# Spreading an attention layer over the feed-forward slots of a graph network kernel

## The chip, the cores and the metric

One NeuronCore of a Trainium2 chip runs the kernel. The metric is device time in microseconds (us) of one execution. The engines are TensorE (PE; its weight loads are PEld), VectorE (DVE), ScalarE (ACT) and GpSimd (POOL); SyncE (SP) and GpSimd issue DMAs. Each engine runs its own instructions in program order and waits on semaphores that other engines raise.

## What is computed

There are 16 graphs of 512 nodes with 256 features and an adjacency matrix each. Three layers (l = 0, 1, 2) attend over neighbours and then apply a feed-forward network. One last attention layer keeps the 16 largest weights of a row, and a layer norm with a skip connection closes each of the two parts.

```python
for l in range(3):
    scores = leaky(si[:, :, None] + sj[:, None, :] + attn_b[l])      # si, sj = x @ attn_w halves
    attn = softmax(where(adj or eye, scores, -inf))
    h = layernorm(x + attn @ x, g1[l], beta1[l])
    ff = gelu(h @ W1[l] + b1[l]) @ W2[l] + b2[l]                      # 256 -> 1024 -> 256
    x = layernorm(h + ff, g2[l], beta2[l])
x = layernorm(x_in + x)                                              # the skip
Wh = x @ W
e = leaky((Wh @ a1)[:, :, None] + (Wh @ a2)[:, None, :])
p = softmax(where(adj > 0, e, -9e15)); p = where(p < 16th largest, 0, p)
out = layernorm(x + elu(p @ Wh))
```

## The kernel before, in words

The 512 nodes of a graph ("batch") lie as four tiles of 128 partitions. All weights stay in SBUF, split into a high and a low fp32r half, so that each product of the feed-forward network takes three matmuls (high x high, high x low, low x high). `up(f)` makes hidden tile f of 8 (128 of 1024 hidden units, 6 matmuls of 512 columns), ScalarE applies gelu twice (`gh` rounded, `gf` full), VectorE subtracts (`gl`), and `down(f)` adds 12 matmuls of 256 columns into the banks `yb`.

Work is cut into slots; `slot(j)` names a layer and a batch. A round has four slots in the order layer 2, layer 1, layer 0, last attention layer, of four neighbouring batches; 19 rounds cover 16 batches, the first three and the last three partly. A step k runs the feed-forward network of slot k, with the attention of slot k+1 woven into its f = 0 to 7, and the dot products and the score row of slot k+2. A slot of the last layer has no feed-forward network. Each engine has its own `step`, written out in full, and its order is that of the code.

The attention of a slot runs: two dot products a tile on VectorE (`dots`, L632), turned into a row by `targets` on TensorE, copied to `small` and put through Prelu by ScalarE (`source_scores`, L485), masked with the row minimum by VectorE (`masked_scores`, L619), exponentials (L463), transposes of each tile (`turn`, L813), copies back (`copy_pT`, L470), `aggregate` (L827), then `attended` (L659) with the first normalisation into a tile `hid`, its transposes, and the split into `hTh` and `hTl`.

For the last layer, TensorE first transposes the features (`turn_features`, L884) and multiplies by W (`features`, L891) into `wh`; the dot products are taken on `wh`; after the exponentials VectorE cuts each tile to its 16 largest values (`cut`, L604: max, match_replace, max, compare and multiply); then turns, `aggregate` with `wh`, ELU and the last normalisation in `wh`.

GpSimd adds b2 to `hid` while the feed-forward network runs (L402 to L406), raises variances to the power -0.5 (`power`, L341), makes the masks (L378), loads adjacency and adds the network's input by DMA for the skip. In full rounds it also normalises the output of layers 2 and 0 (`normalise`, L365, `finish_norm`, L369); VectorE does it elsewhere (L713 to L720).

Of the kernel before, what the change touches and what calls it, by code (L numbers as in the profile page):

```python
# [5 lines left out]

B, N, D, F = 16, 512, 256, 1024
FFN_LAYERS = 3
LAST = FFN_LAYERS
LAYERS = FFN_LAYERS + 1
P = 128
# [7 lines left out]
STREAMS = LAYERS  # L26
ORDER = (2, 1, 0, 3)
ROUNDS = B + LAYERS - 1
SLOTS = ROUNDS * LAYERS
HIDDEN = 3  # L30
BODY = STREAMS * LAYERS
FIRST_STEP = -3
LOOP_FIRST = (LAYERS - 1) * LAYERS + 2
LOOP_COUNT = (SLOTS - LAYERS * (LAYERS - 1) - 2 - LOOP_FIRST) // BODY


def slot(j):

    if not 0 <= j < SLOTS:
        return None  # L40
    layer = ORDER[j % LAYERS]
    b = j // LAYERS - layer
    return (layer, b) if 0 <= b < B else None


def is_ffn(j):
    return slot(j) is not None and slot(j)[0] < FFN_LAYERS


def is_last(j):  # L50
    return slot(j) is not None and slot(j)[0] == LAST


def is_skip(j):
    return slot(j) is not None and slot(j)[0] == FFN_LAYERS - 1


def is_first(j):
    return slot(j) is not None and slot(j)[0] == 0


def is_any(j):
    return slot(j) is not None


def on_pool(j):


    return (is_skip(j) or is_first(j)) and LAYERS * (LAYERS - 1) <= j < SLOTS - LAYERS * (LAYERS - 1) - 2


def skip_on_dve(j):
    return is_skip(j) and not on_pool(j)


def before(kind, j):
    return sum(1 for m in range(max(0, min(j, SLOTS))) if kind(m))


def hidden(k, f):  # L80

    return (FT * before(is_ffn, k) + f) % HIDDEN


def dots_at(k):

    return (2, 3) if is_last(k + 1) else (6, 6) if is_last(k) else (3, 6)


def scores_at(k):  # L90

    return 4 if is_last(k + 1) else 6


class Step:


    def __init__(self, k, turn=None):  # L100
        self.k, self.turn = k, turn

    def count(self, kind, j, per, extra=0):


        c = per * before(kind, j) + extra
        if self.turn is None:
            return c
        return self.turn * (per * (before(kind, LOOP_FIRST + BODY) - before(kind, LOOP_FIRST))) + c

    def batch(self, j):
        b = slot(j)[1]
        return b if self.turn is None else self.turn * STREAMS + b


def run_steps(engine, step):
    for k in range(FIRST_STEP, SLOTS + 1):
        step(Step(k))


def gnn_kernel(nc, x, adj, attn_w, attn_b, W1, b1, W2, b2, g1, beta1, g2, beta2, W, a, out):
# [9 lines left out]
    with ctx:  # L131
# [9 lines left out]

# [7 lines left out]
        a_b = sb("a_b", [P, 2, D])  # L149
        b2_b = sb("b2_b", [P, FFN_LAYERS, D])  # L150
# [9 lines left out]


        feat = [sb(f"feat{q}", [P, NT, D]) for q in range(STREAMS)]
        mask = [sb(f"mask{q}", [P, NT, N], bf16) for q in range(STREAMS)]
        wh = sb("wh", [P, NT, D])

        prob = [sb(f"prob{i}", [P, NT, N]) for i in range(2)]
        small = sb("small", [P, N])
        hid = [sb(f"hid{i}", [P, NT, D]) for i in range(2)]
        hTh = sb("hTh", [P, DT, N], f32r)
        hTl = sb("hTl", [P, DT, N], f32r)  # L170

        gf = sb("gf", [P, 2, N])
        gh = sb("gh", [P, HIDDEN, N], f32r)
        gl = sb("gl", [P, 2, N], f32r)

# [3 lines left out]
        carrier = sb("carrier", [P, 3, NT])  # L179
        low = sb("low", [P, 2, NT])  # L180
        den = sb("den", [P, 2, NT])
        rden = sb("rden", [P, NT])
        top = sb("top", [P, 2, TOP])
# [5 lines left out]

# [4 lines left out]
        sj = tb[0]  # L194

        consts_loaded = sem("consts_loaded")
        ident_ready = sem("ident_ready")
        weights_in = [sem(f"weights_in{i}") for i in range(2)]
        weights_hi = sem("weights_hi")
        weights_lo = sem("weights_lo")  # L200
        x_loaded = sem("x_loaded")
        adj_loaded = sem("adj_loaded")
# [4 lines left out]
        hT_out = sem("hT_out")  # L207
        pT_out = sem("pT_out")
        agg_out = sem("agg_out")
        last_pT_out = sem("last_pT_out")  # L210
        last_agg_out = sem("last_agg_out")
        sj_out = sem("sj_out")
        up_out = sem("up_out")
        down_out = sem("down_out")
        xT_out = sem("xT_out")
        wh_out = sem("wh_out")

        hTh_done = sem("hTh_done")
        pT_copied = sem("pT_copied")
        last_pT_copied = sem("last_pT_copied")  # L220
        small_done = sem("small_done")
        exp_done = sem("exp_done")
        gelu_done = sem("gelu_done")
        xT_copied = sem("xT_copied")
        wh_copied = sem("wh_copied")
        elu_exp = sem("elu_exp")

        hTl_done = sem("hTl_done")
        gl_done = sem("gl_done")
        dots_done = sem("dots_done")  # L230
        masked_done = sem("masked_done")
        cut_done = sem("cut_done")
        elu_in = sem("elu_in")
        ab_read = sem("ab_read")
        last_ab_read = sem("last_ab_read")
        att_var = sem("att_var")
        att_norm = sem("att_norm")
# [3 lines left out]
        ffn_sum = sem("ffn_sum")  # L241
        ffn_var = sem("ffn_var")
        skip_var = sem("skip_var")
        skip_norm = sem("skip_norm")

        mask_made = sem("mask_made")
        diag_made = sem("diag_made")
        score_made = sem("score_made")
        plus_b2 = sem("plus_b2")
        att_rstd = sem("att_rstd")  # L250
        fin_rstd = sem("fin_rstd")
        ffn_rstd = sem("ffn_rstd")
        skip_rstd = sem("skip_rstd")
        pool_norm = sem("pool_norm")
        dve_norm = sem("dve_norm")
# [739 lines left out]
```

## Time and profile before

| what | us |
|---|---|
| three runs | 2361.78, 2366.39, 2368.82 (median 2366.39) |
| the profiled execution, its own time | 2363.72 |
| its span, first to last instruction | 2362.0 |
| busy in the span: PE, DVE, ACT, POOL | 1934.9, 1729.8, 1273.5, 827.2 |
| mean granted clock of TensorE | 0.941 of 2.4 GHz |

Busy time counts instructions, not waits. The chain of work that ended last passes through PE for 40% of the span, through DVE for 14%, through ACT for 10% and through POOL for 6%; for 23% of it the engine waited for nothing that the profile shows. DMA is not scarce: 47 MB were moved in all, 20 GB/s on the mean of the span.

### The profile page before, as it was taken

How to read it: one execution, taken by the hardware profiler on the slowest of the kernel's cores; microseconds unless marked ns; L12 is line 12 of the kernel's file. 1: busy time of each engine (PE TensorE's matmuls, PEld its weight loads, DVE VectorE, ACT ScalarE, POOL GpSimd, SP SyncE). 2: the span in 40 equal slices, each digit the busy share in tenths (PEclk: the TensorE clock that was granted, in tenths of full speed). 3: DMA queues.
4: the chain of work that ended last, by engine and by line, in shares of the span. 5: the costliest groups of instructions: out<-in, count | busy, mean ns of one | idle time of the engine just before them, and what ended most of it. 6: DMA issues, size and time to landing. Idle time of an engine off the chain costs nothing.

```text
span 2362.0 us, 32570 instructions
## 1 busy us (share of the span) xinstructions
PE 1934.9 (82%) x11008; PEld 1668.3 (71%) x11008; DVE 1729.8 (73%) x5060; ACT 1273.5 (54%) x2169; POOL 827.2 (35%) x700
## 2 busy tenths in 40 slices
PE   2587979888888988888898888889888898989653
PEld 1476868777777877777787777768777777867553
DVE  3456775877768687786868788686878868696765
ACT  2445555566465556646555664655566465555432
POOL 2212133343544334354433425344342534411110
PEclk9798989999999999999999999999999999999776
DMA  5100000001000100100010010101001010100010
GB/s 162 36 10 10 19 12 10 10 21 19 12 19 12 28 10 21 19 12 19 12 27 10 21 18 12 27 4 28 10 20 19 12 27 3 27 3 12 10 20 18
DMA packets 51718, 47.32 MB, mean 20 GB/s; under 512 B 13792, under 2 KB 49888, under 8 KB 51552
## 3 DMA queue, kind: packets, MB, share of 16 engines
q0 software_dynamic: 26112, 18.88, 5.8%
q1 hardware_dynamic: 25440, 26.36, 3.4%
q8 instruction: 88, 1.44, 0.2%
q14 instruction: 78, 0.64, 0.1%
HBM read 47.33 MB, written 8.39 MB: 24 GB/s over the span
## 4 chain that ended last, share of the span: by engine, by line
PE 40%; issue 23%; DVE 14%; ACT 10%; POOL 6%; POOLq 3%; DVEq 2%; DMA 1%; SPq 1%; ACTq 0%
PE yb L879 13%; PE fb L865 12%; PE ab L847 9%; PE tb L800 4%; DVE prob L651 3%; DVE hid L651 3%; POOL feat L367 3%; PE ab L896 2%; ACT L510 2%; ACT prob L467 1%; POOL feat L376 1%; ACT gh L510 1%; POOLq L375 1%; ACT gf L511 1%; DVE feat L600 1%
## 5 line engine op out<-in xcount | busy, mean ns | idle before, releaser
L693 DVE TENSOR_TENSOR gl<-gf,gh 128x512 fp32r<-128x512 f32 x384 | 273.9, 714 | 378.2 <-ACT gf L511 347.4
L879 PE MATMUL yb<-w2h,gh 128*128 128x256 f32 x1536 | 449.8, 293 | 48.3 <-DVE gl L693 48.3
L879 PE MATMUL yb<-w2h,gl 128*128 128x256 f32 x1536 | 437.7, 285 | 0.0
L879 PE MATMUL yb<-w2l,gh 128*128 128x256 f32 x1536 | 437.3, 285 | 0.0
L510 ACT ACTIVATE gh<-fb,b_col 128x512 fp32r<-128x512 f32 x384 | 263.5, 686 | 287.6 <-PE fb L865 245.7
L847 PE MATMUL ab<-feat,prob 128*128 128x256 f32 x1536 | 356.0, 385 | 15.5 <-issue 9.5
L879 PEld LDWEIGHTS yb<-w2h,gh 128*128 128x128 f32 x1536 | 297.2, 193 | 84.1 <-DVE gl L693 70.7
L847 PEld LDWEIGHTS ab<-feat,prob 128*128 128x128 f32 x1536 | 288.3, 193 | 61.4 <-issue 25.0
L865 PE MATMUL fb<-hTh,w1h 128*128 128x512 f32 x768 | 267.2, 429 | 59.1 <-ACT gf L511 57.4
L477 ACT ACTIVATE prob<-tb 128x512 f32<-128x512 f32 x256 | 148.3, 592 | 304.5 <-PE tb L800 304.3
L879 PEld LDWEIGHTS yb<-w2l,gh 128*128 128x128 f32 x1536 | 297.4, 194 | 11.9
L879 PEld LDWEIGHTS yb<-w2h,gl 128*128 128x128 f32 x1536 | 297.2, 193 | 0.0
L342 POOL TENSOR_TENSOR rstd_ffn<-veps_ffn,minus_half 128x4 f32<-128x4 f32 x48 | 50.6, 1054 | 685.0 <-DVE veps_ffn L575 685.0
L511 ACT ACTIVATE gf<-fb,b_col 128x512 f32<-128x512 f32 x384 | 262.9, 685 | 0.0
L865 PE MATMUL fb<-hTl,w1h 128*128 128x512 f32 x768 | 250.7, 408 | 0.0
L865 PE MATMUL fb<-hTh,w1l 128*128 128x512 f32 x768 | 249.9, 407 | 0.0
L342 POOL TENSOR_TENSOR rstd_att<-veps_att,minus_half 128x4 f32<-128x4 f32 x48 | 57.1, 1189 | 493.9 <-DVE veps_att L575 493.9
L800 PE MATMUL tb<-ident,prob 128*128 128x128 f32 x1024 | 157.4, 286 | 74.7 <-ACT prob L467 31.3
L800 PEld LDWEIGHTS tb<-ident,prob 128*128 128x128 f32 x1024 | 123.3, 147 | 100.9 <-ACT prob L467 43.4
L467 ACT ACTIVATE prob<-prob,low 128x512 f32<-128x512 f32 x256 | 181.9, 712 | 7.1 <-DVE low L629 5.1
L865 PEld LDWEIGHTS fb<-hTh,w1h 128*128 128x128 f32 x768 | 127.5, 195 | 80.0 <-ACT gf L511 70.0
L865 PEld LDWEIGHTS fb<-hTl,w1h 128*128 128x128 f32 x768 | 150.4, 196 | 37.4
(91 smaller groups left out, 3582.2 us busy)
## 6 DMA issues: line engine op xcount, KB each, us to landing
mask<-in_adj POOLq DMA_DIRECT2D x16, 512.0 KB, 5.5
feat<-in_x SPq DMA_DIRECT2D x16, 512.0 KB, 4.0
feat<-in_x POOLq DMA_DIRECT2D x16, 512.0 KB, 6.2
out<-wh SPq DMA_DIRECT2D x16, 512.0 KB, 2.9
feat<-in_L_gnn_W SPq DMA_DIRECT2D x12, 512.0 KB, 4.1
mask<-in_adj POOLq DMA_DIRECT2D x64, 32.0 KB, 2.2
attn_b_w<-in_L_gnn_attn_w SPq DMA_DIRECT2D x1, 768.0 KB, 4.7
g_b<-in_L_gnn_g SPq DMA_DIRECT2D x2, 384.0 KB, 7.3
```

Of the source, the lines that this page charges most:

```text
L342: return g.tensor_tensor(rstd[kind][:, :], veps[kind][:, :], minus_half[:, :], ALU.pow)
L367: g.tensor_scalar(row, row, mom["ffn"][:, t, 0:1], rstd["ffn"][:, t:t + 1], ALU.subtract, ALU.mult)
L467: ac.activation(p, p, ACT.Exp, bias=low[:, j % 2, t:t + 1], scale=-1.0, accum_out=den[:, j % 2, t:t + 1]).then_inc(exp_done, 1)
L477: ac.activation(prob[j % 2][:, t, :], tb[t % 2][:, :], ACT.Copy).then_inc(copied, 1)
L510: ac.activation(gh[:, i, :], fb[f % 2][:, :], ACT.Gelu, bias=b)
L511: ac.activation(gf[:, f % 2, :], fb[f % 2][:, :], ACT.Gelu, bias=b).then_inc(gelu_done, 1)
L651: v.tensor_tensor_reduce(out=products, in0=rows[:, t, :], in1=vec, scale=1.0, scalar=0.0, op0=ALU.mult, op1=ALU.add, accum_out=dot[:, j % ...
L693: v.tensor_tensor(gl[:, f % 2, :], gf[:, f % 2, :], high, ALU.subtract)\
L800: last = te.transpose(dst[:, n * P:(n + 1) * P], tile, ident[:, :])
L847: last = te.matmul(ab[t // 2][:, (t % 2) * D:(t % 2 + 1) * D], prob[j % 2][:, t, i * P:(i + 1) * P], x_rows[:, i, :], start=(i == 0), stop ...
L865: last = te.matmul(fb[f % 2][:, :], w[:, l, d, cols], h[:, d, :], start=(n == 0 and d == 0), stop=(n == 2 and d == DT - 1))
L879: last = te.matmul(rows, g[:, i, t * P:(t + 1) * P], w[:, l, f, :], start=(f == 0 and n == 0 and t % 2 == 0), stop=(f == FT - 1 and n == 2 ...
```

## The change

The last layer has no slot of its own any more. `ORDER` has 52 slots, 48 of them feed-forward and four empty: layer 0, 1, 2 of three neighbouring batches in turn, and a ramp at either end. For a batch whose layer 2 lies in slot m, the last layer runs in the steps m+1 to m+6: the skip is added by DMA (`added`), normalised with its dot products (`dotted`), scored and the first two tiles cut (`scored`, `cut_pair` 0), the other two tiles cut (`cut_pair` 2), features and ELU (`ended`), output (`put_out`). Each engine's step is written anew around this.

Four computations change. The last layer aggregates the features x and not `wh`, with x as the stationary operand, so the result comes out turned, and W follows: (P @ x) @ W; the 8 feature transposes go. Its scores come from x @ (W a), with W a made once at the start. b2 enters the `yb` banks through a matmul of ones with the high and low halves of b2. The first normalisation is written into the feature tile, `hid` is gone; six feature tiles and five masks are held in place of four, one `prob` in place of two beside `last_prob`. The second normalisation is always on VectorE. Prelu reads the score row from PSUM, ELU is split by Relu on ScalarE, the output scaled by Identity on ScalarE.

```diff
-ORDER = (2, 1, 0, 3)
+    slots = [(0, 0), None, (0, 1), (1, 0), (0, 2), (1, 1), (2, 0)]
+    for r in range(3, B):
+        slots += [(0, r), (1, r - 1), (2, r - 2)]
+    return slots + [(1, B - 1), None, (2, B - 2), None, None, (2, B - 1)]
...
+            def last_aggregate(k, t):
...
+                for d in range(DT):
+                    for i in range(NT):
+                        last = te.matmul(ab[d][:, t * P:(t + 1) * P], feat[b % HELD][:, i, d * P:(d + 1) * P],
+                                         last_prob[:, t, i * P:(i + 1) * P], start=(i == 0), stop=(i == NT - 1))
...
+                        te.matmul(yb[i][:, :], ones[:, :], b2_hl[:, l:l + 1, :].to_broadcast([P, 2, D]),
+                                  start=True, stop=False, skip_group_check=True)
...
...
+            def step(k):
                 for f in range(FT):
                     if is_ffn(k):
                         if f + 2 < FT:
+                            up(k, f + 2)
+                        down(k, f)
+                    if f == 0 and ended(k) is not None:
+                        features(ended(k))
+                    if f == 1 and is_ffn(k + 1):
+                        turn(k, 0)
+                        turn(k, 1)
+                        aggregate(k, 0)
+                        turn(k, 2)
+                        turn(k, 3)
+                        for t in range(1, NT):
+                            aggregate(k, t)
+                    if f == 5 and is_ffn(k + 1):
+                        turn_hidden(k)
+                if is_ffn(k + 1):
+                    up(k + 1, 0)
+                if cut_pair(k) is not None:
+                    last_turn(k, cut_pair(k)[1])
+                if is_ffn(k + 1):
+                    up(k + 1, 1)
+                if is_ffn(k + 2):
+                    targets(k)
+                if dotted(k) is not None:
+                    last_targets(k)
+                if cut_pair(k) is not None:
+                    last_turn(k, cut_pair(k)[1] + 1)
+                    for i in range(2):
+                        last_aggregate(k, cut_pair(k)[1] + i)
...
+                    if f == 1:
+                        if cut_pair(k - 1) is not None:
+                            copy_agg_T(*cut_pair(k - 1))
+                        if is_ffn(k + 1):
+                            for t in range(NT):
+                                scores(k, t)
+                        if scored(k) is not None:
+                            for t in range(NT):
+                                last_scores(scored(k), t)
+                        if ended(k) is not None:
+                            split_elu(ended(k))
+                        if is_ffn(k + 1):
+                            for t in range(NT):
+                                exponentials(k, t)
+                                if t >= 2:
+                                    copy_pT(k, t - 2)
+                            copy_pT(k, 2)
+                            copy_pT(k, 3)
+                        if ended(k) is not None:
+                            act.wait_ge(elu_split, 2 * NT * (ended(k) + 1))
+                            ac.activation(under, under, ACT.Exp, scale=-1.0).then_inc(elu_exp, 1)
+                        if cut_pair(k) is not None:
+                            b, t = cut_pair(k)
+                            last_exponentials(b, t)
+                            last_exponentials(b, t + 1)
+                    if f == 3 and put_out(k) is not None:
+                        last_output(put_out(k))
+                    if f == 7:
+                        if is_ffn(k + 1):
                             for d in range(DT):
+                                act.wait_ge(hT_out, DT * ffns(k + 1) + d + 1)
                                 ac.activation(hTh[:, d, :], tb[d][:, :], ACT.Copy).then_inc(hTh_done, 1)
+                        if cut_pair(k) is not None:
+                            b, t = cut_pair(k)
+                            last_copy_pT(b, t)
+                            last_copy_pT(b, t + 1)
...
+                    if f == 1:
+                        if is_ffn(k + 1):
+                            for t in range(NT):
+                                masked_scores(k, t)
+                        if scored(k) is not None:
+                            for t in range(NT):
+                                last_masked_scores(scored(k), t)
+                        if dotted(k) is not None:
+                            dve.wait_ge(skip_added, 16 * (dotted(k) + 1))
+                            v.tensor_copy(carrier[:, 3, :], minus_half[:, :])
+                            variance("skip", feat[dotted(k) % HELD], skip_var)
                         if is_ffn(k - 1):
+                            ffn_moments(k)
+                            ffn_output(k)
+                        if dotted(k) is not None:
+                            dve.wait_ge(skip_rstd, dotted(k) + 1)
+                            normalise("skip", feat[dotted(k) % HELD])
+                            dve.drain()
+                            last_dots(dotted(k), 0)
+                            dve.drain()
+                            last_dots(dotted(k), 1)
...
+                    if f == 6:
+                        if cut_pair(k) is not None:
+                            cut_second_eight(*cut_pair(k))
+                        if is_ffn(k + 2):
+                            dots(k, 0)
+                    if f == 7:
+                        if is_ffn(k + 1):
                             for d in range(DT):
+                                dve.wait_ge(hTh_done, DT * ffns(k + 1) + d + 1)
                                 v.tensor_tensor(hTl[:, d, :], tb[d][:, :], hTh[:, d, :].bitcast(f32), ALU.subtract)\
                                  .then_inc(hTl_done, 1)
+                        if is_ffn(k + 2):
+                            dots(k, 1)
+                        if cut_pair(k) is not None:
+                            b, t = cut_pair(k)
+                            cut_first_eight(b, t + 1)
+                            cut_second_eight(b, t + 1)
```

The steps shown are, in this order, that of TensorE, that of ScalarE behind its gelu pair, and that of VectorE behind gl. At f = 0 VectorE adds `yb` to the features, f = 2 has `attended(k)` and f = 3 its variance. At f = 4 VectorE centres the next slot's rows and at f = 5 it scales them, and the first half of the first cut stands there.

## Rows read from the trace of the kernel before

**Rows 1.** The page's engine table: busy us, share of the span, instructions.
```profile
PE 1934.9 (82%) x11008; PEld 1668.3 (71%) x11008; DVE 1729.8 (73%) x5060; ACT 1273.5 (54%) x2169; POOL 827.2 (35%) x700
```

**Rows 2.** Timeline of POOL: start, us, instruction; rstd_fin of batches 0 and 12.
```profile
507.51 1.17 POOL L342 TENSOR_TENSOR rstd_fin<-veps_fin,minus_half 128x4 f32<-128x4 f32 x1
...
2152.80 1.17 POOL L342 TENSOR_TENSOR rstd_fin<-veps_fin,minus_half 128x4 f32<-128x4 f32 x1
```

**Rows 3.** Busy us by stretch: length, then each engine, granted clock, DMA.
```profile
0.00:507.50 507.50, 379.13 (x2122) 325.81 (x2123) 318.45 (x927) 252.78 (x423) 140.01 (x124) 0.92 0.13 33
...
2152.80:2362.00 209.20, 124.05 (x641) 103.87 (x639) 136.31 (x390) 74.41 (x128) 33.32 (x42) 0.78 0.08 17
...
1344.45:1481.56 137.11, 119.99 (x690) 103.62 (x689) 107.08 (x313) 78.91 (x137) 56.41 (x46) 0.96 0.09 17
```

**Rows 4.** Timeline of PE behind a slot of the last layer; idle time in brackets.
```profile
1440.84 0.65 PE L800 MATMUL tb<-ident,dot 128*128 128x128 f32 x4 [3.16 <-DVE source L657]
...
1442.11 1.05 PE L865 MATMUL fb<-hTh,w1l 128*128 128x512 f32 x2
```

**Rows 5.** Timeline of PE: starts of a down, an up, a down; longer groups.
```profile
1386.09 0.28 PE L879 MATMUL yb<-w2h,gh 128*128 128x256 f32 x1
...
1387.50 0.63 PE L865 MATMUL fb<-hTh,w1h 128*128 128x512 f32 x2
...
1388.90 0.28 PE L879 MATMUL yb<-w2h,gh 128*128 128x256 f32 x1
...
1416.68 5.35 PE L847 MATMUL ab<-feat,prob 128*128 128x256 f32 x24
...
1215.30 3.62 PE L896 MATMUL ab<-wg,prob 128*128 128x256 f32 x16
...
1210.19 1.04 PE L800 MATMUL tb<-ident,feat 128*128 128x128 f32 x8
```

**Rows 6.** Timeline of DVE: groups and single instructions of a full round.
```profile
1333.20 1.67 DVE L593 SCALAR_TENSOR_TENSOR hid<-hid,rstd_att,beta_b 128x256 f32<-128x256 f32 x4
...
1346.39 0.68 DVE L629 CUSTOM_DVE_ANT_0 prob<-prob,mask 128x512 f32<-128x512 f32 x1
...
1389.18 1.41 DVE L580 BATCH_NORM_STATS2 stats_ffn<-feat 128x6 f32<-128x256 f32 x4
...
1397.17 0.43 DVE L651 CUSTOM_DVE_ANT_0 prob<-feat,attn_b_w 128x256 f32<-128x256 f32 x1
...
1398.56 0.68 DVE L693 TENSOR_TENSOR gl<-gf,gh 128x512 fp32r<-128x512 f32 x1
...
1401.45 0.15 DVE L609 COPY carrier<-minus_half 128x1 f32<-128x1 f32 x1
...
1404.54 0.68 DVE L693 TENSOR_TENSOR gl<-gf,gh 128x512 fp32r<-128x512 f32 x1
```

**Rows 7.** Timelines of DVE and POOL at the same moment.
```profile
1436.68 3.44 DVE L651 CUSTOM_DVE_ANT_0 hid<-feat,attn_b_w 128x256 f32<-128x256 f32 x1
...
1437.47 2.36 POOL L406 TENSOR_TENSOR hid<-hid,b_b 128x1024 f32<-128x1024 f32 x1
```

**Rows 8.** Timeline of ACT: scores, an exponential, a table load, gelu, next gelu.
```profile
1382.46 2.56 ACT L494 ACTIVATE prob<-small,source 128x512 f32<-128x512 f32 x4
...
1388.21 0.71 ACT L467 ACTIVATE prob<-prob,low 128x512 f32<-128x512 f32 x1
...
1390.44 1.28 ACT L510 ACT_TABLE_LOAD   x1
1391.73 0.69 ACT L510 ACTIVATE gh<-fb,b_col 128x512 fp32r<-128x512 f32 x1
...
1392.89 0.69 ACT L510 ACTIVATE gh<-fb,b_col 128x512 fp32r<-128x512 f32 x1
```

**Rows 9.** Timeline of POOL: rstd_att of two neighbouring slots in the fill.
```profile
246.82 1.19 POOL L342 TENSOR_TENSOR rstd_att<-veps_att,minus_half 128x4 f32<-128x4 f32 x1 [17.18 <-DVE veps_att L575]
...
281.63 1.19 POOL L342 TENSOR_TENSOR rstd_att<-veps_att,minus_half 128x4 f32<-128x4 f32 x1 [5.04 <-DVE veps_att L575]
```

More of the change, by code:

```diff
@@ L80, in hidden @@
-def hidden(k, f):
[L82 to L113, printed above, removed]
@@ new lines, in is_first, with is_third, batch, ffns @@
+def is_first(j):
+    return is_ffn(j) and slot(j)[0] == 0
+def is_third(j):
+    return is_ffn(j) and slot(j)[0] == FFN_LAYERS - 1
+def batch(j):
+    return slot(j)[1]
+def ffns(j):
+    return sum(1 for m in range(max(0, min(j, len(ORDER)))) if is_ffn(m))
+def hidden(k, f):
+    return (FT * ffns(k) + f) % HIDDEN
+def added(k):
+    return batch(k - 1) if is_third(k - 1) else None
+def dotted(k):
+    return batch(k - 2) if is_third(k - 2) else None
+def scored(k):
+    return batch(k - 3) if is_third(k - 3) else None
@@ L451, in _ @@
+                if is_first(k + 4):
+                    load_adjacency(batch(k + 4))
+            for k in range(FIRST_STEP, LAST_STEP + 1):
+                step(k)
         @block.scalar
@@ new lines, in ffn_moments, with ffn_output, step @@
+            def ffn_moments(k):
+                variance("ffn", feat[batch(k - 1) % HELD], ffn_var)
+            def ffn_output(k):
+                l, b = slot(k - 1)
+                rows = feat[b % HELD]
+                centre("ffn", rows, g2_b[:, l, :])
+                dve.wait_ge(ffn_rstd, ffns(k))
+                done = scale("ffn", rows, beta2_b[:, l, :])
+                if l == FFN_LAYERS - 1:
+                    done.then_inc(ffn_norm, 1)
+                dve.drain()
+            def step(k):
@@ new lines, in step @@
+                    if f == 2 and is_ffn(k + 1):
+                        attended(k)
+                    if f == 3 and is_ffn(k + 1):
+                        variance("att", feat[batch(k + 1) % HELD], att_var)
+                    if f == 4:
+                        if is_ffn(k + 1):
+                            centre("att", feat[batch(k + 1) % HELD], g1_b[:, slot(k + 1)[0], :])
+                        if ended(k) is not None:
+                            rows = feat[ended(k) % HELD][:, :, :].rearrange("p t d -> p (t d)")
+                            dve.wait_ge(elu_exp, ended(k) + 1)
+                            v.scalar_tensor_tensor(out=rows, in0=under, scalar=-1.0, in1=rows,
+                                                   op0=ALU.add, op1=ALU.add)
@@ L787, in step @@
+                        if ended(k) is not None:
+                            variance("fin", feat[ended(k) % HELD], fin_var)
                 for c in chunks_at(k):
                     split_low(c)
-            run_steps(dve, step)
+            for k in range(FIRST_STEP, LAST_STEP + 1):
+                step(k)
         @block.tensor
```

949 lines of the change are left out of this document (411 added, 538 removed).

## The prediction

> **What bounds the kernel now.** I read four views in order. The page's engine table first: TensorE is the busiest engine, but only 82% of the span [rows 1], so it is not a wall of matmuls. Then the timeline of GpSimd, whose rstd_fin instruction runs once in a batch and so marks the rounds: from batch 0 to batch 12 it takes 2152.80 - 507.51 = 1645.3 us [rows 2], 137.1 us a round of four slots. Busy times by stage [rows 3] then split the run into a fill of 507.5 us, twelve full rounds, and a drain of 209.2 us. In one round TensorE is busy 120.0 of 137.1 us at a mean granted clock of 0.96, VectorE 107.1, ScalarE 78.9. Last, the timeline of TensorE shows where the other 17 us lie: most of them round the slot of the attention layer, which has no feed-forward work to hide behind; one such stretch of 3.16 us stands in [rows 4]. Behind it the granted clock sits at its lower level (1.2 GHz) for some us: a pair of up matmuls, 0.63 us at 2.4 GHz [rows 5], lasts 1.05.
>
> What TensorE must do in a round at the full clock, from start-to-start times [rows 5]: a down, 12 instructions of 256 columns, is 1.41 us (0.117 each), an up 1.40; aggregation 24 instructions in about 5.1 us, so 0.21 each; features 16 in 3.6; transposes about 0.125 each. A feed-forward slot is 8 x 2.81 + 32 x 0.21 + 28 x 0.125 = 33 us, the attention layer 28 x 0.125 + 3.6 + 32 x 0.21 = 14, a round 3 x 33 + 14 = 113. So a round is 24 us longer than its matmuls: 17 idle, 7 half clock.
>
> **The change, part by part.**
> **TensorE.** b2 by ones matmul adds two 512-column matmuls to a slot: 2 x 0.234 (a sixth of an up each) = 0.47, 1.4 a round. x @ (W a) and (P @ x) @ W take out the 8 transposes of the features, -1.0. The aggregation turned round has 64 instructions of 128 columns in place of 32 of 256. Bounds: 64 x 0.105, if half the columns are half the time, = 6.7, and 64 x 0.21 = 13.4 if they are not; I take 64 x 0.117 = 7.5, since a down streams 256 columns with a weight load for each at that step. The sum is 114 us a round (113 to 120).
> The Trainium skill (TensorE: Matmul & The Clock Gate, Back-to-back issue gap) speaks against this turn: at 128 columns a stream of load and matmul pairs costs 81 ns a matmul where the columns alone would cost 56, because the load is not hidden. By that ratio the term would be 64 x 0.105 x 1.45 = 9.7, an estimate, 2.2 us a round more than mine; no row here has a two-pass matmul of 128 columns.
>
> **VectorE** gets the feed-forward normalisation of all slots, which GpSimd did for two of three in the full rounds. Back-to-back instructions start some 0.08 us sooner than their lengths say [rows 6], so I count steps: four scalar_tensor_tensor 1.6; four statistics and their end 2.5; a masked tile 0.67; four dots 1.39; a cut of one tile 3.09; a gl 0.61; a sum or an hTl of two, 1.2. A feed-forward slot is 4.9 (gl) + 1.2 + 2.7 + 2 x 2.5 + four groups of four 6.6 + drains and reciprocal 0.7 + attended 1.6 + hTl 1.2 + dots 3.0 = 26.9. The attention layer is 2.7 + 2.6 (skip variance) + 1.5 + 3.3 + 12.4 (cuts) + 2.9 (ELU, reciprocal) + 2.6 = 28.0. A round is 3 x 26.9 + 28.0 = 108.7: near the 107.1 now, and below TensorE.
> Part of the 107.1 is no work. A dot product that takes 0.42 us lasted 3.44, until the end of the b2 addition on GpSimd [rows 7]. The change removes that addition, the gamma and beta tensor instructions and the normalisation on GpSimd, so I count VectorE at undisturbed steps. The mask instructions stay.
>
> **ScalarE** [rows 8]: a gelu pair 1.17, four scores 2.56, an exponential 0.71, a table load 1.28 with the next activation 1.29 after its start. The copy of the score row (0.6 a slot) goes, the splitting of the ELU (8 short activations, about 2.7) and the output scaling (4, about 1.3) come. It has 76 us a round, far from a bound, but it is in order, and its chain counts. Relu and Identity occur in no row; if each use cost two table loads it would be 5.2 us a round, and nothing at the other end. I take nothing, since Copy and Prelu run between gelus and between exponentials without a load.
>
> **GpSimd and SP.** GpSimd keeps four short power instructions and four mask tiles a slot group; each power is reached before it is wanted (ffn: 1.05 us under the 1.75 of the centring). The added x, the diagonals and the stores are issued a slot or more ahead of need: nothing.
>
> **A round, slot by slot.** All three kinds of slot are followed from the start of gl of f = 7.
> Layer 0 (second pair of cuts): VectorE: hTl, dots, cut, 6.6 us; transposes on TensorE and their copy on ScalarE, 8.0; two gelu pairs, 10.3. TensorE meanwhile has two ups, two turns and the pair of aggregations and is through at 11.2, so copy_agg_T ends at 12.1. Scores 14.7, table 16.0, exponentials and copies 22.1, the last layer's two exponentials 23.5, table and gelu 26.0, gl 26.7. Then VectorE has attended 2.0, gl 0.6, variance 2.5, gl, centre 1.75, gl, scale 1.6, half a cut 1.6, gl, 1.5, dots 1.4: the next f = 7 at 41.5. TensorE has 39 us of work in it, and idles about 0.4 before the turns and 2.0 before the last down.
> Layer 1 (dotted and ended): TensorE is through with features at 18.1, so the splitting ends at 20.4; exponentials start at 21.7, the last aggregation ends at 32.4, then six downs and four ups: 46.5, idle 4. VectorE's block between gl of f = 1 and f = 2 is 16 us long, but ends at 28.7, before gelu at 31.5: hidden, with 2.8 to spare.
> Layer 2 (scored, first cuts): no aggregation precedes it: gelu pairs done at 6.3, eight scores 11.5, exponentials 12.8, last aggregation 23.5, f = 7 at 38.2; idle 4.
> Sum 126.2. For hops that I took at 0.1 us, masks that stretch VectorE and a clock drop I add 2.8, an estimate from the 3 us that one disturbance costs here [rows 4, 7]: **129 us** against 137.1.
>
> **Fill and drain.** Attention to attention is 34.8 us in the fill [rows 9]; the first slot starts some 4 us sooner, the empty second slot shows its attention chain of 27 us. First slot 62 to 80, weights 90, empty slot to 117, five slots of 35.3 and 8 us of weight splitting to 301, then 36 + 40 + 39.4 + 42.7 + 47.9: batch 0 ends at 507, where it ends now. So the fill gains nothing. From there 34 slots are 11 x 129 + 39.1 = 1458, then one slot without a following attention and an empty one, 33 + 30: 2028, against 2152.8. The drain is about 192 us against 209.2: 33 + 12 + 30 to batch 13, 30 + 14 + 20 to 14, 17 + 11 + 18 + 7 to the end. Together 2220 us of span, 2222 by the profiled execution's own time (2363.7, span 2362.0). The median of the runs shown is 2.7 us above that execution: **2225 us**, 6% less.
>
> **Rivals.**
> (a) The chain through ScalarE and VectorE is longer than by hand: 135 to 138 us a round, since each slot passes about ten hops and each costs 0.2 to 0.3 us more. For it: VectorE and ScalarE wait for each other in every slot. 12 x 6 to 12 x 9 more: 2297 to 2333.
> (b) TensorE becomes the only bound, 116 us a round: the 10 us of stalls vanish because engines drift into a better phase. Against it: in order, the exponentials cannot start before the scores. 2225 - 12 x 13 = 2069; half of it 2147.
> (c) VectorE becomes the bound and it gets slower. By the mean lengths of its groups, without overlap, its round is 126 us, and my schedule leaves it idle for 17.5 us a round while gelu waits behind the exponentials. If both hold, a round is 144: 2225 + 12 x 15 = 2405. It decides from 141.4 us a round on, where the time passes 2373. Against it: the overlap of 0.08 us is seen in every block [rows 6].
> (d) The attention layer does not spread: its steps wait for one another across slots, and its 14 us on TensorE stay as exposed as now, 137 a round: 2225 + 12 x 8 = 2321. For it: the steps hang on one semaphore chain. Against it: each step is queued behind another batch's feed-forward work, which is ready.
>
> **How the numbers follow.** Forecast (2150 to 2290) 0.60; (a) 0.18; (b) 0.08; (c) 0.10; (d) 0.04. The likeliest time is 2225. The range takes in the costs of 6 us a round of the turned aggregation and most of (a), and half of (b): 2140 to 2325. 0.3% (7 us) is about what a measurement of this kernel can tell from no change. Faster by more: forecast, (a), (b) and (d), 0.90; (c) is split into 0.02 within it and 0.08 slower.
>
> **What would show it.** Rounds of 129 us between instances of rstd_fin; TensorE's granted clock near 0.98 in them, with idle stretches under 3 us, before the turns of f = 1 and before the last down; VectorE near 109 us busy a round, with no dot above 1 us; two table loads a slot; batch 0 ending near 507 us. It would be wrong if VectorE were busy 126 us a round, if gl of f = 2 waited for the normalisation and not for gelu, or if the turned aggregation cost more than 10 us a batch.

## The result and the profile after

The changed kernel takes 2189.07 us (median of four runs, 2182.90 to 2190.03) against 2364.77 for the kernel before beside it: a ratio of 0.925, interval 0.9227 to 0.9274, 176 us less. The forecast was 2225, range 2140 to 2325.

The engine table of the changed kernel's page (its span is 2188.1 us) answers to [rows 1]:

```profile
PE 1897.4 (87%) x11492; PEld 1668.2 (76%) x11492; DVE 1662.1 (76%) x5158; ACT 1263.5 (58%) x2278; POOL 463.4 (21%) x516
```

TensorE is busy 37.5 us less although it has 484 matmuls more, and idle 290.7 us against 427.1. So 136 of the 174 us of span are idle time, and the rest goes with the mean granted clock, which went from 0.941 to 0.958.

Busy times by stage answer to [rows 3]: fill to batch 0, batches 0 to 12, drain; then one round.

```profile
0.00:496.08 496.08, 412.35 (x2451) 362.28 (x2451) 347.41 (x1066) 271.04 (x464) 111.13 (x118) 0.96 0.15 35
496.08:1998.48 1502.40, 1371.62 (x8400) 1206.83 (x8399) 1206.51 (x3774) 908.33 (x1657) 327.17 (x362) 0.98 0.09 17
1998.48:2188.10 189.62, 113.45 (x645) 99.13 (x644) 108.15 (x319) 84.15 (x160) 25.10 (x37) 0.79 0.09 19
...
1135.06:1261.33 126.27, 116.45 (x721) 102.86 (x719) 102.48 (x322) 77.29 (x143) 29.26 (x32) 0.99 0.10 19
```

The fill became 11.4 us shorter, the stretch from batch 0 to batch 12 142.9, the drain 19.6. Between batch 0 and batch 11 (rstd_fin at 496.08 and 1893.54) a round lasts 127.04 us.

What TensorE waited for between batch 0 and batch 12, in the kernel before (first fence, 1645 us) and after (second, 1502 us); columns: waiting line and tile, releaser, total us, times, longest.

```profile
PE tb L800 <- DVE source L657: 64.3, 35, 3.5
PE fb L865 <- ACT gf L511: 46.2, 24, 2.6
PE yb L879 <- DVE gl L693: 42.2, 36, 2.3
PE tb L800 <- DVE hid L593: 32.4, 12, 4.6
```

```profile
PE yb L900 <- DVE gl L693: 53.7, 46, 1.8
PE tb L784 <- ACT prob L447: 33.8, 24, 4.5
PE ab L838 <- ACT prob L458: 17.8, 34, 0.6
PE tb L784 <- DVE last_prob L632: 14.6, 20, 2.2
```

Three waits are gone: for the dots (`source`), for the first gelu after the attention slot, and for the normalised tile: 143 us. Those for the exponentials and the cuts are new, 48 us, and the wait of the last downs for gl is 11 us longer. That was the result, but it names only where TensorE stood. What set the time was found by experiments.

### The profile page after: what moved, and what is told of

The parts are those of the page before. It is cut to its first block, busy times and chain, and to the rows that moved or that the text cites. A ratio compares the mean times of both kernels' runs of the same rounds, so it can differ in the third digit from the quotient of the medians.

```text
span 2188.1 us, 33491 instructions
## 1 busy us (share of the span) xinstructions
PE 1897.4 (87%) x11492; PEld 1668.2 (76%) x11492; DVE 1662.1 (76%) x5158; ACT 1263.5 (58%) x2278; POOL 463.4 (21%) x516
## 4 chain that ended last, share of the span: by engine, by line
PE 42%; DVE 23%; ACT 20%; issue 7%; DVEq 6%; DMA 1%; POOLq 1%; POOL 0%; SPq 0%; ACTq 0%
PE ab L838 13%; PE fb L881 10%; PE yb L900 8%; DVE gl L693 5%; PE ab L851 5%; ACT prob L447 4%; DVE prob L641 4%; PE tb L784 4%; ACT prob L431 3%; ACT L447 3%; DVE feat L588 2%; PE ab L859 2%; DVE feat L582 2%; ACT last_prob L441 2%; DVE stats_att L577 2%
## 5 line engine op out<-in xcount | busy, mean ns | idle before, releaser
L900 PE MATMUL yb<-w2h,gh 128*128 128x256 f32 x1536 | 438.1, 285 | 60.5 <-DVE gl L693 60.3
L838 PE MATMUL ab<-feat,prob 128*128 128x256 f32 x1536 | 371.0, 397 | 22.0 <-ACT prob L458 22.0
L900 PEld LDWEIGHTS yb<-w2h,gh 128*128 128x128 f32 x1536 | 288.4, 188 | 86.1 <-DVE gl L693 74.2
L838 PEld LDWEIGHTS ab<-feat,prob 128*128 128x128 f32 x1536 | 297.1, 199 | 72.2 <-issue 32.5
L881 PE MATMUL fb<-hTh,w1h 128*128 128x512 f32 x768 | 266.6, 428 | 11.7 <-ACT gf L496 11.6
L462 ACT ACTIVATE last_prob<-tb 128x512 f32<-128x512 f32 x64 | 38.3, 598 | 258.2 <-PE tb L784 258.2
L881 PEld LDWEIGHTS fb<-hTh,w1l 128*128 128x128 f32 x768 | 147.7, 192 | 36.4
L335 POOL TENSOR_TENSOR rstd_att<-veps_att,minus_half 128x4 f32<-128x4 f32 x48 | 65.8, 1372 | 500.7 <-DVE veps_att L572 500.5
L784 PE MATMUL tb<-ident,prob 128*128 128x128 f32 x768 | 113.4, 288 | 56.2 <-ACT prob L447 54.9
L458 ACT ACTIVATE prob<-tb 128x512 f32<-128x512 f32 x192 | 108.3, 588 | 89.6 <-PE tb L784 89.4
L784 PEld LDWEIGHTS tb<-ident,prob 128*128 128x128 f32 x768 | 92.4, 148 | 75.2 <-ACT prob L447 68.8
```

The costliest lines, as they stand in the source:

```text
L335: return g.tensor_tensor(rstd[kind][:, :], veps[kind][:, :], minus_half[:, :], ALU.pow)
L458: ac.activation(prob[:, t, :], tb[t % 2][:, :], ACT.Copy).then_inc(pT_copied, 1)
L784: last = te.transpose(dst[:, n * P:(n + 1) * P], tile, ident[:, :])
L838: last = te.matmul(ab[t // 2][:, (t % 2) * D:(t % 2 + 1) * D], prob[:, t, i * P:(i + 1) * P], feat[batch(j) % HELD][:, i, :], start=(i == ...
L881: last = te.matmul(fb[f % 2][:, :], w[:, l, d, cols], h[:, d, :], start=(n == 0 and d == 0), stop=(n == 2 and d == DT - 1))
L900: last = te.matmul(rows, g[:, i, t * P:(t + 1) * P], w[:, l, f, :], start=False, stop=(f == FT - 1 and n == 2), skip_group_check=True)
```

## Experiments

Each kernel was timed beside the kernel before. Differences are to the 2189.07 us of the changed kernel unless said otherwise.

**The two halves of a cut.** The first cut of a pair stood in halves ahead of gl of f = 6 and f = 7. It is put whole at the end of f = 1, ahead of gl of f = 2, before which VectorE was idle for 5.23 us in the slot with the second pair and 3.71 us in that with the first.

```diff
@@ VectorE, end of f == 1
+                        if cut_pair(k) is not None:
+                            cut_first_eight(*cut_pair(k))
+                            cut_second_eight(*cut_pair(k))
@@ f == 5 and f == 6
-                        if cut_pair(k) is not None:
-                            cut_first_eight(*cut_pair(k))
-                        if cut_pair(k) is not None:
-                            cut_second_eight(*cut_pair(k))
```

> The changed kernel with one move: VectorE cuts the first tile of a pair at the end of f = 1, ahead of gl of f = 2, and no longer in two halves at f = 5 and f = 6. Chain theory (a round is TensorE's 116 us plus the stalls that the chain through ScalarE and VectorE makes): in the trace of the changed kernel VectorE idles 5.2 us before gl of f = 2 in the layer-0 slot, and TensorE waits 1.7 us before the last down in the slots of layers 0 and 2. The move puts 3.1 us into the idle time and takes them off the chain behind it: 3 to 4 us a round, 2130 to 2155 us. TensorE-alone theory (only matmul work counts): no change, 2185 to 2193. VectorE-bound theory: no change, the work is the same.

Measured: 2115.29 us (2113.16 to 2117.51), 74 less, which is more than the range had; ratio to the kernel before 0.8946 (0.8931 to 0.8961). Rounds went from 127.04 to 120.9 us (rstd_fin of batch 0 at 490.92, of batch 11 at 1821.18). One round by engine (columns as above), then batches 0 to 11 in the changed kernel before the edit (the same stretch with the edit stands under "No cuts at all"), then TensorE's waits from batch 0 to 11 with the edit:

```profile
1097.75:1217.97 120.22, 114.26 (x721) 101.52 (x719) 103.39 (x322) 77.30 (x143) 28.76 (x33) 1.00 0.10 19
...
496.08:1893.54 1397.46, 1284.60 (x7901) 1131.65 (x7899) 1126.77 (x3532) 850.67 (x1553) 310.94 (x341) 0.99 0.09 18
```

```profile
PE tb L783 <- ACT prob L447: 28.4, 22, 1.7
PE ab L837 <- ACT prob L458: 17.4, 33, 0.6
PE yb L899 <- DVE gl L693: 14.7, 22, 1.1
PE tb L783 <- DVE last_prob L632: 2.2, 8, 0.5
```

The wait for gl fell to 14.7 us (53.3 between the same batches before the edit): 3.5 us a round, which is what was expected. The rest of the 6.1 is two terms that were not expected: the wait for the cut tiles (`last_prob`) fell from 12.4 to 2.2 us, 0.9 a round, and TensorE's busy time for the same matmuls from 1284.6 to 1265.8 us, 1.7 a round, with the granted clock of one round going from 0.99 to 1.00. My schedule's half cuts, 2 x (1.6 + 1.5), come to the same sum, but from one gl of f = 7 to the next only the layer-2 slot gained 3.1 us (37.8 to 34.7); the layer-0 slot gained 2.1 (41.0 to 38.9, where my schedule has 39 us of TensorE's work) and the layer-1 slot, which has no cut, 0.8. VectorE does the same work, so it was the place of the work and not its amount.

**Both cuts early.** Now the other cut of the pair, which stood behind gl of f = 7, takes the free halves at f = 5 and 6.

```diff
@@ f == 5, f == 6 (first cut at the end of f == 1 as above)
-                            cut_first_eight(*cut_pair(k))
+                            cut_first_eight(cut_pair(k)[0], cut_pair(k)[1] + 1)
...
-                            cut_second_eight(*cut_pair(k))
+                            cut_second_eight(cut_pair(k)[0], cut_pair(k)[1] + 1)
@@ behind gl of f == 7
-                            cut_first_eight(b, t + 1)
-                            cut_second_eight(b, t + 1)
```

> Both tiles' cuts are moved: the first tile's whole at the end of f=1, as in the kernel that had 2115 us, and the second tile's in halves at f=5 and f=6, so that none is left behind gl of f=7. Chain theory: the 3.1 us that still stand between gl of f=7 and the first gl of the next slot go from the chain in the two slots of a round that have cuts, but 3.1 us come back at f=5 and f=6 there, where TensorE's last downs wait for gl; what is gained is what VectorE had free at f=5 and f=6: 0 to 3 us a round, 2080 to 2115 us. Rival, that the cut behind gl of f=7 was already beside the next slot's transposes and gelu: nothing is gained and the halves cost, 2115 to 2150.

Measured: 2169.19 us (2167.83 to 2169.53), 54 more than with the one cut early. The rival held, and worse than it said. TensorE's waits from batch 0 to 11:

```profile
PE yb L901 <- DVE gl L693: 53.4, 45, 2.1
PE tb L785 <- ACT prob L447: 28.5, 22, 1.7
PE ab L839 <- ACT prob L458: 17.4, 33, 0.6
```

The wait for gl is back at 53.4. A cut at f = 5 and 6 stands in TensorE's way, a cut behind f = 7 does not: there VectorE is beside the next slot's transposes and gelu.

**No cuts at all** (the 16 largest are not picked; each cut is one tiny copy).

> The changed kernel without the cut to the 16 largest: one tiny copy stands for each cut, so 12 us a round leave VectorE. Chain theory: the slots of layers 0 and 2 lose 3.1 us before the last down and 3.1 behind it, and run into TensorE's work (39 and 34 us): 5 to 6 us a round, 2100 to 2130 us. VectorE-bound theory: 12 us a round, 2010 to 2040 us. TensorE-alone theory: 2185 to 2193.

Measured: 2088.80 us, 100 less, a little below the chain's range. By stages (fill, batches 0 to 11, drain), first without cuts, then with the one early cut:

```profile
0.00:489.61 489.61, 409.75 (x2451) 361.60 (x2451) 336.24 (x1046) 270.89 (x464) 110.97 (x119) 0.95 0.15 35
489.61:1816.38 1326.77, 1265.64 (x7901) 1125.15 (x7899) 1012.30 (x3312) 850.37 (x1553) 309.88 (x342) 0.99 0.10 19
1816.38:2088.30 271.92, 197.63 (x1146) 172.83 (x1144) 144.78 (x482) 141.69 (x265) 41.98 (x57) 0.85 0.09 18
```

```profile
0.00:490.92 490.92, 411.30 (x2451) 362.49 (x2451) 348.00 (x1066) 271.02 (x464) 111.32 (x118) 0.95 0.15 35
490.92:1821.18 1330.26, 1265.78 (x7901) 1122.54 (x7899) 1135.00 (x3532) 850.38 (x1553) 307.99 (x341) 0.99 0.10 19
1821.18:2113.40 292.22, 196.47 (x1146) 170.95 (x1144) 188.62 (x562) 141.84 (x265) 42.24 (x57) 0.84 0.08 16
```

VectorE has 123 us less to do in the middle stage, and the stage is 3.5 us shorter: once one cut is moved, cuts are free in the rounds. Of the 25 us by which the spans differ, 20 lie in the drain, where fewer feed-forward slots stand beside them. VectorE's work is not the bound: that theory's 2010 to 2040 is refuted.

**The last layer's exponentials first** on ScalarE, ahead of two copies, in the kernel with one early cut and in that with both.

```diff
+                        if cut_pair(k) is not None:
+                            b, t = cut_pair(k)
+                            last_exponentials(b, t)
+                            last_exponentials(b, t + 1)
                         if is_ffn(k + 1):
                             copy_pT(k, 2)
                             copy_pT(k, 3)
```

> The kernel of 2115 us with the last layer's two exponentials on ScalarE ahead of the two copies of the transposed probabilities of the third and fourth tile, instead of behind them. Chain theory: VectorE's cuts hang on these exponentials and start 1 to 2 us sooner in two slots of a round, while TensorE's aggregation gets its copies about 1.4 us later: 2095 to 2115. Rival, that VectorE's cut no longer sets anything: no change or a loss by the later copies, 2113 to 2145.

Measured: 2113.36 us (2107.12 to 2114.38) beside 2115.29, within the scatter of the runs. TensorE's wait for gl stays (14.7 us from batch 0 to 11 without the move, 14.8 with it): the cut at the end of f = 1 has room already.

> Both moves together: no cut behind gl of f=7, and the last layer's exponentials first. If each acts by the chain by itself, the two differences to 2115 us add: 2075 to 2115. If the two act on the same wait, the sum is no more than the larger of them.

Measured: 2157.61 us, 11.6 less than with both cuts early alone, and 44 more than the line above. The differences don't add, and the range was missed because it rested on that of both cuts early.

**ScalarE's part.** Relu takes the place of both gelus (another function is computed), so no tables are loaded in the rounds.

```diff
-                        ac.activation(gh[:, hidden(k, f), :], y, ACT.Gelu, bias=bias)
-                        ac.activation(gf[:, f % 2, :], y, ACT.Gelu, bias=bias).then_inc(gelu_done, 1)
+                        ac.activation(gh[:, hidden(k, f), :], y, ACT.Relu, bias=bias)
+                        ac.activation(gf[:, f % 2, :], y, ACT.Relu, bias=bias).then_inc(gelu_done, 1)
```

> The changed kernel with Relu in place of both gelus, so that the gelu is left out and ScalarE loads no table between gelu and exponential. Chain theory: two loads of 1.28 us leave ScalarE's chain in each slot, which removes most of TensorE's waits before the turns (1.5, 2.3 and 0.3 us in the three slots) and brings gelu of f = 2 forward: 5 to 7 us a round, 2090 to 2130 us. TensorE-alone theory: 2185 to 2193. VectorE-bound theory: 2185 to 2193.

Measured: 2116.84 us (2116.29 to 2119.21), 72 less, inside the chain's range. Rounds are 122.2 us (4.9 less, where six loads of 1.28 are gone). TensorE's waits from batch 0 to 11:

```profile
PE yb L900 <- DVE gl L693: 48.3, 44, 1.8
PE ab L838 <- ACT prob L458: 16.7, 33, 0.6
PE tb L784 <- DVE last_prob L632: 13.4, 21, 1.0
PE tb L784 <- ACT prob L447: 3.0, 11, 0.3
```

The wait for the exponentials is all but gone (28.4 between the same batches before the edit), that for gl stays: two links of the chain with a price each. Whether the two prices add was not tried.

**TensorE's part.** The ones matmuls are left out, so b2 is not added.

```diff
-                        te.matmul(yb[i][:, :], ones[:, :], b2_hl[:, l:l + 1, :].to_broadcast([P, 2, D]),
-                                  start=True, stop=False, skip_group_check=True)
```

> The changed kernel without the two ones matmuls of each slot, so b2 is left out. TensorE-alone theory: 48 x 0.47 = 22 us less, 2167 us. Chain theory: only where TensorE leads, the layer-1 slot and half of the others: 10 to 18 us less, 2171 to 2179 us.

Measured: 2186.40 us (2183.95 to 2187.96), 3 less, which is within the scatter of the runs. TensorE's busy time fell by 17.5 us and its idle time rose by 15.5: less than either theory said. TensorE does not set the time.

**The b2 addition put back on GpSimd**, in the changed kernel.

```diff
+                    g.tensor_tensor(h, h, b2_b[:, l:l + 1, :].to_broadcast([P, NT, D]), ALU.add).then_inc(plus_b2, 1)
...
-                        te.matmul(yb[i][:, :], ones[:, :], b2_hl[:, l:l + 1, :].to_broadcast([P, 2, D]),
```

> The changed kernel with this part undone: GpSimd adds b2 to the feature rows behind the transposes, as in the kernel before, and the ones matmuls go. Port theory (a two-input instruction of GpSimd holds VectorE up until it ends): 48 additions of 2.4 us fall on gl, dots and cuts at f = 5 to 7 of a chain that has no slack there, 1 to 2.4 us a slot, less 0.3 for the matmuls: 2220 to 2290 us. Rival (VectorE has slack, the disturbance is hidden): 2165 to 2195 us.

Measured: 2244.52 us (2239.55 to 2245.65), 55 more. Rounds are 131.2 us. One place on three engines of this kernel's timeline (start, us, engine, line, operation; in brackets the idle time before it):

```profile
1189.31 2.38 POOL L370 TENSOR_TENSOR feat<-feat,b_b 128x1024 f32<-128x1024 f32 x1 [3.79 <-PE tb L773]
```

```profile
1189.54 2.69 DVE L620 SCALAR_TENSOR_TENSOR last_prob<-last_prob,top 128x512 f32<-128x512 f32 x1
...
1193.54 0.68 DVE L681 TENSOR_TENSOR gl<-gf,gh 128x512 fp32r<-128x512 f32 x1
```

```profile
1194.27 0.38 PE L883 MATMUL yb<-w2h,gh 128*128 128x256 f32 x1 [3.65 <-DVE gl L681]
```

The last instruction of the half cut, 0.75 us elsewhere, lasts 2.69 and ends 0.5 us after GpSimd's addition; gl follows behind it and the dots, and TensorE stands idle for 3.65 us where it was 1.70 in the changed kernel. From batch 0 to 11 its wait for gl is 98.7 us, against 53.3. By groups, that instruction's mean went from 751 to 1488 ns (x64) and the masked tile's from 682 to 817 (x192). The Trainium skill (SBUF — State Buffer, Who interferes with whom) states that a VectorE instruction with two inputs in SBUF contends with a GpSimd instruction that reads SBUF; this row agrees.

**The kernel before without that addition** (b2 is not added; a tiny GpSimd instruction holds its place).

```diff
-                    g.tensor_tensor(h, h, bias, ALU.add).then_inc(plus_b2, 1)
+                    g.tensor_tensor(waited[:, :], minus_half[:, :], minus_half[:, :], ALU.mult).then_inc(plus_b2, 1)
+                    pool.drain()
```

> The kernel before with a tiny instruction in place of the b2 addition on GpSimd, so b2 is left out and one of its disturbances of VectorE goes. If quiet on GpSimd were the main part of the gain: 2250 to 2300 us. If the order is: the two disturbed dot products of a round (about 1 us hidden and 3 us in front of the score row of the slot behind the last layer) give 2 to 4 us a round: 2310 to 2345 us.

Measured: 2305.91 us (2303.91 to 2306.63), 0.9751 of the kernel before: 58 less, between the two ranges. From either side the addition costs 55 to 58 us, 1.2 for each of the 48. VectorE's busy time fell by 64 us, rounds from 137.1 to 133.25, and batch 0 ends at 496.02, 11.5 us sooner, as in the changed kernel. TensorE's wait for the dots from batch 0 to 12, the largest of the kernel before, is down from 64.3 us to

```profile
PE tb L801 <- DVE source L658: 10.4, 25, 0.6
```

while its wait for gl rose from 42.2 to 66.7. So of the three waits that the change took away, that for the dots goes mostly with the b2 addition and not with the order.

The four kernels with and without the addition can be set side by side. Without b2 the kernel before takes 2305.91 us and the changed one 2186.40, 119.5 less; with b2 on GpSimd they take 2363.90 and 2244.52, 119.4 less. The addition costs 58 us in either. So the two shares add: of the 176 us, 58 are the addition's, less 3 for the ones matmuls, and some 119 are the rest of the change.

**The kernel before with every second normalisation on VectorE**, b2 left on GpSimd.

```diff
-    return (is_skip(j) or is_first(j)) and LAYERS * (LAYERS - 1) <= j < SLOTS - LAYERS * (LAYERS - 1) - 2
+    return False
```

> The kernel before with the second normalisation of every slot on VectorE, as in the changed kernel, and the b2 addition left on GpSimd. Contention theory (GpSimd's operations with a tensor for a second operand stretch VectorE's): GpSimd loses its normalisation of two slots of a round, and VectorE gains about 2 x 3.4 us of work but loses the stretching: 2330 to 2365. Work theory: only the 6.9 us a round are added to VectorE's 107 and stand before the gelu-linked instructions in part: 2385 to 2440.

Measured: 2358.10 us, 0.9975 of the kernel before (0.9965 to 0.9985). VectorE is 49.5 us busier and GpSimd 262 less, and the time falls by 5 or 6 us: the exchange by itself is worth almost nothing, but not the loss that the added work alone would be. That is in the range of the contention theory; whether VectorE's work is less stretched or merely has room was not separated.

**An empty slot in each round** of the changed kernel: the same steps, with one in four that has no feed-forward work.

```diff
-        slots += [(0, r), (1, r - 1), (2, r - 2)]
+        slots += [(0, r), (1, r - 1), (2, r - 2), None]
```

> The changed kernel with an empty slot at the end of each full round, as the last layer had one of its own: 13 more steps without feed-forward work, everything else as it is. Spreading theory (the gain comes from having no slot without feed-forward work): each empty slot shows the attention chain of the next slot, about 25 to 28 us of which 7 to 10 are TensorE work that moves there: 15 to 22 us a round more, 2390 to 2480 us, slower than the kernel before. Rival (the gain comes from cheaper arithmetic and an undisturbed VectorE, and the order matters little): under 5 us a round, 2190 to 2250 us.

Measured: 2356.20 us (2355.91 to 2357.75), 167 more, 12.8 for each of 13 empty slots, and 0.9969 of the kernel before. Rounds are 139.0 us, where rival (d) of the prediction, no spreading, had 137. TensorE's largest waits in one such round (139.84 us), with its busy times:

```profile
PE tb L784 <- DVE feat L588: 8.4, 1, 8.4
PE tb L784 <- ACT prob L447: 5.7, 2, 4.5
```

```profile
1144.32:1284.16 139.84, 120.59 (x719) 105.88 (x718) 102.80 (x322) 80.23 (x144) 28.49 (x33) 0.94 0.09 17
```

With nothing to do beside the attention, TensorE waits for the normalised features once and for the exponentials longer, and the clock falls to 0.94, which makes the same matmuls 4 us longer. It fell below the range I gave, but is far from the rival's. The four new computations and the quieter GpSimd are all still there: with an empty slot a round they bring about 7 us against the kernel before (2362.95 beside it). But an empty slot is not the old slot: that one held the 14 us of the last layer's TensorE work, which here lies in the other steps. So an empty slot costs more than undoing the order would: 167 us, where all of the change but the b2 addition is worth 119.

**The aggregation not turned** (256 columns again, half as many instructions; the output is then not the reference's).

```diff
-                for d in range(DT):
-                    for i in range(NT):
-                        last = te.matmul(ab[d][:, t * P:(t + 1) * P], feat[b % HELD][:, i, d * P:(d + 1) * P],
...
+                for i in range(NT):
+                    last = te.matmul(ab[t % 2][:, (t // 2) * D:(t // 2 + 1) * D], last_prob[:, t, i * P:(i + 1) * P],
+                                     feat[b % HELD][:, i, :], start=(i == 0), stop=(i == NT - 1))
```

> The changed kernel with the last aggregation not turned: 32 instructions of 256 columns in place of 64 of 128, on the same operands; the result is laid out otherwise, so the product with W is not the one wanted. By the step of 0.109 us seen for the turned one, 7.0 us a batch against 6.8: no change, 2183 to 2195 us. If turning cost a load that is not hidden (9.7 us a batch): 2140 to 2165 us.

Measured: 2185.25 us (2181.17 to 2191.18): no change. In the changed kernel's timeline 32 such matmuls start at 1174.17 and what follows starts at 1177.67:

```profile
1174.17 3.74 PE L851 MATMUL ab<-last_prob,feat 128*128 128x128 f32 x32
1177.67 0.71 PE L881 MATMUL fb<-hTh,w1h 128*128 128x512 f32 x2
```

That is 0.109 us each, 7.0 a batch where I took 7.5. The estimate of 9.7 by the Trainium skill (TensorE: Matmul & The Clock Gate, Back-to-back issue gap) does not hold here: 0.109 us is half of the 0.21 that such fp32 matmuls take for 256 columns, so no time for the load of each shows.

## Why the prediction was right

**The bound and the source of the gain: right.** The 24 us a round beyond TensorE's own work, most of them round the attention layer's slot, are what the change went for. The empty slot shows it from the other end: a slot without feed-forward work brings the rounds back to 139 us, though it is emptier than the old one.

**A round: 129 us forecast, 127.04 measured.** The schedule by hand gave 126.2, and the 2.8 us on top were 0.8: that is the mis-sized term, 22 us over eleven rounds. Of the three disturbances that I added it for, the stretching of VectorE's instructions did not come (the masked tile's mean is 682 ns) and longer hops don't show in the sum; a clock drop did, but a small one (0.99). By slots, from one gl of f = 7 to the next, that round has 41.0, 47.4 and 37.8 us for layers 0, 1 and 2, where the schedule has 41.5, 46.5 and 38.2. In the layer-0 slot the cut behind f = 7 ends 6.6 us after the start of gl of f = 7 (forecast 6.6), gl of f = 2 comes at 25.8 (forecast 26.7), and it waits for gelu as the schedule says:

```profile
1192.75 0.69 DVE L693 TENSOR_TENSOR gl<-gf,gh 128x512 fp32r<-128x512 f32 x1 [5.23 <-ACT gf L496]
```

TensorE's idle stretches in that round lie where they were put, before the turns and before the last downs, none over 1.74 us. Some of them:

```profile
1142.46 1.36 PE L784 MATMUL tb<-ident,prob 128*128 128x128 f32 x8 [0.91 <-ACT prob L447]
1144.45 1.97 PE L838 MATMUL ab<-feat,prob 128*128 128x256 f32 x8 [0.62 <-ACT prob L458]
1167.71 0.38 PE L900 MATMUL yb<-w2h,gh 128*128 128x256 f32 x1 [1.70 <-DVE gl L693]
```

**The fill: 11 us too long.** "So the fill gains nothing" was wrong. I built the fill from its rows in the kernel before [rows 9], which hold GpSimd's b2 addition, and had counted the rounds without it. Without the addition the kernel before reaches batch 0 at 496.02 us too; with the addition put back the changed kernel reaches it at 502.15. So in the changed kernel the addition accounts for 6 of the 11 us; the cause of the other 5 stays open.

**The b2 addition: seen, but not priced.** I took VectorE at undisturbed steps because of [rows 7], which was right: the mean dot is 424 ns, against 482 and 753 for the two places of before. But the prediction had no figure for it. It was 55 to 58 us by itself, a third of the gain, and it adds to the rest of the change, as the four kernels above show.

**VectorE's round: 108.7 forecast, 102.5 measured.** I added steps, which hold the gaps that drains leave; a busy time does not. It changed nothing, since gl of f = 2 waits for gelu, so rival (c) had no ground: once one cut is moved, VectorE's work can be cut by 123 us in the rounds for 3.5 us of time. ScalarE was 77.3 (forecast 76), TensorE 116.45 (114, and some time at the lower clock level).

**The other terms.** Relu and Identity brought no table loads: of the 103 loads in the trace after, 102 lie ahead of gelus and exponentials, two a slot, and one at the start. The ones matmuls cost some 3 us of time, no more than the runs scatter, for 17.5 us of TensorE. From batch 12 to the end it took 189.6 us (forecast 192). Terms, then: 11 for the fill, 22 for the rounds, 2 for the drain, less 3 where the rounds end: 32 of the 36 us by which the forecast was high. The other 4: I had added 2.7 us from the profiled execution to the median, and here the median lies 0.9 below it (2189.98).

**The rivals.** (a), more for each hop, did not come. (b), TensorE alone, failed by the ones matmuls: its idle time grew when its work shrank. But some 6 us a round of the way to it were to be had: my schedule has the half cuts ahead of f = 7, and I did not ask whether they had to stand there. The kernel with one cut at the end of f = 1, at 2115 us, is faster than both kernels of the change; TensorE is then busy 114.3 of 120.2 us of a round.

What stays open: how the 119 us beside the b2 addition divide between the order and the other computations; what the new x @ (W a) and (P @ x) @ W are worth alone wasn't tried. They take the 8 feature transposes from TensorE, 1.0 us a round by the prediction's sum. If that work is worth as little as that of the ones matmuls, where 17.5 us of TensorE were worth 3, it is a few us in all, an estimate. The turned aggregation is worth nothing (2185.25 without it).

## What to carry to other kernels

Spread work that has no matmuls over steps that do, and follow one round by hand from a single marker; it gave a round within 1%. Then ask of each piece on the following engine where that engine has its longest idle stretch, and whether the piece could stand there: the same cut cost 3 us a slot ahead of the last downs and next to nothing elsewhere. When a disturbance is taken away, take it out of the fill and the drain as well.

## What the runs showed of the hardware

A GpSimd addition of two fp32 tensors in SBUF (2.38 us) holds up a VectorE instruction with two SBUF inputs until its end: 0.75 us became 2.69, and 48 such additions cost 55 to 58 us in two differently ordered kernels. fp32 matmuls of 128 columns with a weight load each ran at 0.109 us, and the same work in half as many of 256 columns took no less time (2185.25 us against 2189.07). And a stall can cost TensorE twice: with both cuts early its busy time was 14.5 us longer than with one (1888.0 against 1873.6 us) for the same matmuls, at a mean granted clock of 0.959 against 0.963. It need not: with Relu for gelu TensorE waited almost as long for gl (48.3 us against 53.4 from batch 0 to 11), and its busy time was 1865.9 us at 0.969. Which stalls bring the clock down was not tried.
